# An attention half inside a gated feed-forward stage: VectorE's order of maximum, cast, division and gates, and a mask added by TensorE

### What is the reference?

```python
# x: (4, 4096, 1024); 16 heads of 64; keys from a stride-3 convolution (1,366 of them)
x = x + layernorm(attention(layernorm(x)))          # softmax(q k / 8 + mask * -1e9) v, then Wo
h = silu(x1 @ w1.T * w1_s) * (x1 @ w2.T * w2_s)     # x1 = layernorm(x); 1024 -> 4096, "gated" layer
h = gelu(h @ h1.T * h1_s)                           # 4096 -> 4096
h = gelu(h @ h2.T * h2_s)                           # 4096 -> 4096
x = x + layernorm(h @ w3.T * w3_s)                  # 4096 -> 1024
```

### What was edited?

In a gated half unit VectorE's program went: mask addition and maximum, first gate, cast, division (reciprocal and multiplication), second gate. It now goes: maximum, cast, division, first gate, second gate. This holds for both halves; the second has no maximum and no division. For the first 30 attention steps of the second half, VectorE's mask addition is left out, and TensorE adds the mask into `ps_b` by a matmul of the identity with the mask columns, accumulated on the scores. The other 98 steps keep the addition on VectorE.

```diff
--- before.py
+++ after.py
@@ -143,6 +143,7 @@
 
 NF = 176
 B0 = 2
+MASK_PE = 30
 LAG = 2
 WO_AT = 136
 LOADS = [("a", n) for n in range(28)]
@@ -707,8 +708,9 @@
                     v.wait_ge(s_exp, i - 3)
                 if i == 0:
                     v.wait_ge(s_expa, 128)
-                ordered(v.tensor_tensor(ps_b[:, m0:w], ps_b[:, m0:w], maskb[:, MASK_AT[kind]:MASK_AT[kind] + mw],
-                                        ALU.add))
+                if i >= MASK_PE:
+                    ordered(v.tensor_tensor(ps_b[:, m0:w], ps_b[:, m0:w], maskb[:, MASK_AT[kind]:MASK_AT[kind] + mw],
+                                            ALU.add))
                 v.tensor_reduce(att[:, i % 4:i % 4 + 1], ps_b[:, 0:w], AX.X, ALU.max, negate=True).then_inc(s_max, 1)
 
             def normalise_b(i):
@@ -800,16 +802,15 @@
                 for hs in range(160):
                     if ch == 0 and B0 < hs <= B0 + 128:
                         row_max_b(hs - B0 - 1)
-                    if hs < 32:
-                        gate(ch, 2 * hs)
-                        if ch and hs < 4:
-                            y_sums(0, 2 * hs)
                     for p in range(cast_end(NF * ch + hs - 1) if ch + hs else POS[("f", 4)],
                                    cast_end(NF * ch + hs)):
                         cast(p)
                     if ch == 0 and B0 < hs <= B0 + 128:
                         normalise_b(hs - B0 - 1)
                     if hs < 32:
+                        gate(ch, 2 * hs)
+                        if ch and hs < 4:
+                            y_sums(0, 2 * hs)
                         gate(ch, 2 * hs + 1)
                         if ch and hs < 4:
                             y_sums(0, 2 * hs + 1)
@@ -1202,10 +1203,19 @@
                     t.wait_ge(s_oeva, 16)
                 else:
                     t.wait_ge(s_exp, i)
+                kind = _kind(8 + jj)
+                m0, on_pe = w - MASK_W[kind], i < MASK_PE
                 for c0 in range(0, w, 512):
                     c1 = min(w, c0 + 512)
                     ins = t.matmul(ps_b[:, c0:c1], qb[k][hh * 64:hh * 64 + 64, jj * 128:(jj + 1) * 128],
-                                   kb[k][hh * 64:hh * 64 + 64, c0:c1], start=True, stop=True)
+                                   kb[k][hh * 64:hh * 64 + 64, c0:c1], start=True, stop=not on_pe or c1 <= m0)
+                if on_pe:
+                    for c0 in range(0, w, 512):
+                        a, b = max(c0, m0), min(w, c0 + 512)
+                        if a < b:
+                            ins = t.matmul(ps_b[:, a:b], ident[:, :],
+                                           maskb[:, MASK_AT[kind] + a - m0:MASK_AT[kind] + b - m0],
+                                           start=False, stop=True)
                 ins.then_inc(s_s, 1)
 
             def times_v_b(i):
```

### What does the profiler show before the change?

How to read it: one execution, slowest core, us unless ns; L and a number is a source line. 1 busy time by engine, 2 the same in 40 slices (tenths; PEclk the granted TensorE clock), 3 DMA queues, 4 the chain that set the end, 5 groups by cost and what they waited for, 6 DMA issues and landing times.

```text
span 3260.4 us, 42063 instructions; the slowest of 8 cores (3243.4 to 3260.4 us)
## 1 busy us (share of the span) xinstructions
PE 3017.6 (93%) x15375; PEld 1418.6 (44%) x15640; DVE 1144.1 (35%) x1738; ACT 1100.4 (34%) x1645; POOL 215.5 (7%) x259
## 2 busy tenths in 40 slices
PE   3788776888899999999999999999999999999997
PEld 2544353333444444444444444444444444444443
DVE  4335534444544444444433323543111111111113
ACT  3235534355555555555543420321011110111002
POOL 1123123000000000000001100200000000000002
PEclk9899888999999999999999999999999999999999
DMA  7836665555666576666556655744444444444452
GB/s 214 266 104 143 126 185 163 169 142 152 151 176 169 177 178 167 177 179 167 164 178 229 208 187 148 239 174 169 151 149 151 154 155 155 155 155 152 148 198 102
DMA packets 305529, 548.50 MB, mean 168 GB/s; under 512 B 231280, under 2 KB 232432, under 8 KB 256176
## 3 DMA queue, kind: packets, MB, share of 16 engines
q1 hardware_dynamic: 292368, 510.13, 52.0%
q0 software_dynamic: 12960, 35.67, 3.5%
HBM read 458.16 MB, written 33.03 MB: 151 GB/s over the span
## 4 chain that ended last, share of the span: by engine, by line
PE 79%; DVE 6%; DMA 5%; ACT 4%; issue 4%; SPq 0%; DVEq 0%; ACTq 0%; POOL 0%; POOLq 0%
PE pf L1281 54%; PE pf L1260 7%; PE pf L1304 6%; PE po_b L1220 2%; DMA stage<-aw 2%; PE ps_b L1207 2%; PE pf L1097 2%; PE pr L1141 1%; DVE ring L632 1%; PE pg L1159 1%; DVE att L712 1%; PE pg L1132 1%; ACT pb L974 1%; ACT L993 1%; DVE att L687 1%
## 5 line engine op out<-in xcount | busy, mean ns | idle before, releaser
L1281 PE MATMUL pf<-hsl,ring 128*128 128x512 bf16 x4001 | 888.6, 380 | 7.1 <-issue 1.6
L1281 PE MATMUL pf<-csl,ring 128*128 128x512 bf16 x4008 | 886.5, 380 | 5.1 <-issue 0.8
L632 DVE CAST ring<-stage 128x2048 bf16<-128x2048 f32 x352 | 428.3, 1236 | 928.1 <-PE pf L1281 781.3
L1281 PEld LDWEIGHTS pf<-csl,ring 128*128 128x128 bf16 x4096 | 396.9, 98 | 487.9 <-issue 12.3
L1281 PEld LDWEIGHTS pf<-hsl,ring 128*128 128x128 bf16 x4096 | 394.7, 98 | 492.6 <-issue 23.6
L1260 PE MATMUL pf<-x2T,ring 128*128 128x512 bf16 x2002 | 456.8, 387 | 28.1 <-DVE hsl L775 17.8
L1260 PEld LDWEIGHTS pf<-x2T,ring 128*128 128x128 bf16 x2048 | 200.5, 99 | 281.7 <-issue 55.2
L974 ACT ACT_TABLE_LOAD x128 | 164.2, 1283 | 238.1 <-DVE att L712 238.1
L1003 ACT ACTIVATE hsl<-pf,scales 128x512 bf16<-128x512 f32 x128 | 87.8, 687 | 453.5 <-PE pf L1281 452.9
L1003 ACT ACT_TABLE_LOAD x116 | 148.8, 1283 | 247.8 <-PE pf L1281 247.4
L1304 PE MATMUL pf<-ring,hsl 128*128 128x512 bf16 x1003 | 220.2, 379 | 1.1
(11 more groups left out here) (123 smaller groups left out, 1762.6 us busy)
## 6 DMA issues: line engine op xcount, KB each, us to landing
stage<-fw SPq DMA_DIRECT2D x352, 1024.0 KB, 6.4
stage<-aw SPq DMA_DIRECT2D x32, 1024.0 KB, 7.8
lx<-x_kv SPq DMA_DIRECT2D x33, 512.0 KB, 5.9
xresa<-x_own SPq DMA_DIRECT2D x8, 512.0 KB, 5.1
xp_d<-xresa POOLq DMA_DIRECT2D x8, 512.0 KB, 3.4
xresb<-x_own SPq DMA_DIRECT2D x8, 512.0 KB, 7.2
xp_d<-xresb POOLq DMA_DIRECT2D x8, 512.0 KB, 4.0
xra<-xp_d SPq DMA_DIRECT2D x8, 512.0 KB, 9.8
```

The lines of the kernel that those rows point to most:

```text
L632: v.tensor_copy(dst, stage[p % 2][:, :]).then_inc(s_cast, 1)
L1281: ins = t.matmul(pf[2 * (m % 2) + th][:, :], cut(wt, k, 128), src[:, k * 1024 + th * 512:k * 1024 + th * 512 + 512], start=(k == 0), stop= ...
```

### How fast was the old version?

| | before |
|---|---|
| median of 3 runs | 3264.29 us (lowest 3261.27) |
| the profiled execution | 3262.06 us, span of its slowest core 3260.4 us |
| busy in the span | PE 93%, DVE 35%, ACT 34%, POOL 7% |
| PE in 560 to 600 us of the span | 31.56 of 40 us, granted clock 0.85 |
| PE in 600 to 640 us, 640 to 680 us, 760 to 800 us | 34.60, 33.88, 33.78 of 40 us |
| PE in 920 to 960 us | 39.69 of 40 us |
| mean of one, DVE | row maximum 1308 ns, mask addition 331 ns, cast 1236 ns, gate 749 ns |
| mean of one, ACT | exponential 1180 ns, SiLU 686 ns, each table load 1283 ns |
| ScalarE's idle time, 560 to 850 us, ended by DVE's row maximum | 113.4 us in 27 waits |
| PE's, 600 to 850 us, ended by the transposing DMA | 22.4 us in 16 waits |

### What was predicted before the run?

The VectorE-ScalarE loop bounds gated attention half units before, TensorE (about 8.3 us) after. A 38 us gain less about 4 and 2 us at the start nets 32 us, giving 3231 us, 80% range 3219 to 3248.

### Did it help?

Faster: a run takes 1.0% less time than it did.

The changed kernel takes 0.9895 of the time of before, 95% interval 0.9878 to 0.9911, about 34 us less; the profiled execution took 3231.77 us, with a span of 3230.1 us on its slowest core (core 4; core 6 before).

What follows compares the result with a forecast made beforehand.

Steps and rivals of the forecast that it cites:

- the forecast's mechanism: Gated half units with attention: a 10.02 us loop through VectorE and ScalarE is the limit; cast, division and mask addition leave it.
- 8.3 forecast: Gated half units 4 to 32: TensorE becomes the limit at about 8.3 us each, 8.17 plus about 0.13 for mask matmuls.
- 38 forecast: Gated half units 4 to 32: 28 times 1.37 us, 38 us gained.
- The forecast's 7.8: Remaining loop through VectorE and ScalarE: 7.2 us by the table's means, about 7.8 with hand-overs, under TensorE's time.
- The forecast's way to a slower time: Division waits for the exponential ahead of both gates, keeping the loop as long as before; with added costs, 3274 us.
- The mask's move: Mask addition leaves the VectorE and ScalarE loop; its matmuls add about 0.13 us to TensorE's half unit.
- The transposing DMA's waits: Gated stage: the earlier division sends the transposing DMA off sooner, so its waits should go.
- The cost at the start: First gate behind waiting casts: about 4 us uncovered from tile 4's cast, about 2 us in half unit 2.
- that the second half shouldn't change: Second half: VectorE has slack there, so no change in time.
- 32 predicted: Net gain after the start's cost, 32 us; all that follows is bound by TensorE, so the end moves as much.

### Why was the prediction right?

It said 3231 us (3219 to 3248); the changed kernel took 3226.73 and 3231.77 us, 0.9895 of before.

**The main cause: the cast and the division left the loop that set the half unit.** That was the forecast's mechanism, and it holds. Before, VectorE and ScalarE passed one half unit after another in a chain of maximum, exponential, SiLU, first gate, cast, division, second gate, mask, next maximum: 10.02 us where the scores have 1,280 columns, while TensorE takes 8.39 in the changed kernel (8.16 to 8.31 without the mask's matmuls). VectorE stood idle for 4.95 us ahead of the first gate and then did the cast and the division with ScalarE waiting. Now the cast runs beside ScalarE's first table load and the division beside its second, and TensorE is the limit: 28 half units went from 9.67 to 8.24 us each (8.3 forecast), 40 us in all (38 forecast), on the slowest cores of the two profiles. The loop's links came out as they were read from the trace: with only the mask addition taken out 9.62 us, with mask and division out and the cast left in 8.89, with mask and cast out and the division left in 8.49. In the changed kernel ScalarE waits 0.55 us for TensorE's piece in a half unit of 8.39, so the loop itself would take about 7.84. The forecast's 7.8 isn't the same quantity: it was added up from means over all widths, and at 1,280 columns the maximum and the exponential take 0.33 us more than these means (1.49 and 1.33 against 1.308 and 1.180 us), so by these widths it was some 0.3 us too long. Nothing hung on it, as TensorE's time is longer. The forecast's way to a slower time, that the division, which waits for the exponential, holds the gates back, didn't come: the division ends at 707.11 us, and the first gate waits another 1.18 us for the SiLU.

**Which of the two moves mattered.** The gated stage took 314.3 us before and 278.0 with the full change. With the division put back behind the first gate and the cast left early it took 278.9; with the cast put back and the division left early 296.2. The cast put back costs twice, since the engine that issues DMAs does so in its program's order and has a later tile's load ahead of the transposing DMA: with the cast late, that load waits for the cast and the DMA waits behind the load. With the DMA put ahead of the load the same late cast gave 285.6 us. So 7.6 us of its 18.2 are the loop's and 10.6 the queue's. The prediction didn't see the queue; neither before nor in the changed kernel does it play this part, as the cast is done before the division in both. The loop's part isn't the cast's alone, then: beside a mask on TensorE, the early cast without the early division gives 35.4 of the 36.3 us, and the early division without the early cast, with the DMA ahead of the load, 28.7. The two don't add up, because TensorE's time is a floor under the loop. The cast's new place with both the mask and the division as before wasn't tried.

**The mask's move gave nothing beside the new order.** It was counted as a part of the loop that leaves. With the mask addition back on VectorE and only the order changed, the stage took 276.9 us, 1.1 less than with the mask on TensorE, and TensorE had no waits from 600 to 850 us: the loop with the addition is still no longer than TensorE's time, and TensorE is spared the extra matmuls. With the mask alone moved, the stage got 8.4 us shorter on the four cores that could be read, and the one time was 3259.16 us.

**The transposing DMA's waits were mostly a symptom.** That they would go was right: 22.4 us of TensorE's waits before, none after. They didn't set the half unit: with the cast back in the loop and the DMA sent off 0.45 us behind the division, TensorE had none of these waits, and a half unit still took 8.88 us; with the cast early and the division late, the DMA left 2.7 us later than in the changed kernel, and TensorE had none either. Before, they cost a little all the same: the half units that took longer than the shortest with as many columns add up to 1.4 to 5.7 us on a core, 3.3 on average, an upper bound, roughly, of what these waits added to the loop.

**The cost at the start was right.** The first gate now stands behind a cast that waits 9.13 us for the transposed input, and in half unit 2 behind a cast that waits for a piece of its own half unit. 6 us were predicted; with the first gate put back ahead of the cast in half units 0 and 2 alone the stage was 5.5 us shorter.

**One step was wrong: that the second half shouldn't change.** VectorE was said to have slack there; but half unit 2 of the second half has the same dependency as that of the first: its cast waits for the second piece of that half unit, and the first gate stood ahead of that cast before. In the changed kernel TensorE waits 2.21 us for it at 2014 us, and the stretch of the second half grew from 1326.0 to 1328.9 us, the mean of eight cores; with the first gate put back ahead of the cast in half units 0 and 2 it was 1326.6. What offsets a part of it was also not forecast: the first two half units behind the gated stage take 16.76 instead of 18.88 us, and the layers behind the stage 1.6 us less on average.

**The sum.** Stage 314.3 to 278.0, less 36.3 us (32 predicted); the layers behind it less 1.6; the second half more 2.9: 35.0 us less, as the ratio says (0.0105 of 3264 is 34). Behind the stage TensorE is busy nearly throughout (595.9 of the 600 us from 1200 to 1800 us, before and after), so the end moved by what the stage gained. That the total came within 3 us of the 32 forecast is in part an offset: the stage gained 4.3 us more and the layers behind it 1.6, and the second half lost 2.9.

### What carries over to other kernels?

In an engine's in-order program, put work that is due at any time during a half unit (a cast for a later tile) where the engine waits for another one anyway, and not between two links of the loop that the others wait for; the trace gives the loop's links as differences between starts of consecutive instructions, and here they added and subtracted to within 0.01 us. Links stand in for each other: once the loop is shorter than TensorE's time, taking out one more brings nothing (the mask here). Then go through the first rounds by hand in every stage that shares the program: an operation moved ahead brings its own waits along, and those of the start-up aren't those of the steady state. The program of the engine that issues DMAs ran in order here as well: a load that waited for a late cast held back a transposing DMA that had been ready for 3.6 us (709.46 to 713.10 us).

### What was not expected of the hardware?

- TensorE's clock behind a stop. Behind the wait of 10.68 us at the start, the granted clock was 0.50 (the 1.2 GHz level) for the 5.6 us that follow, and 1.00 in the 5.3 us after those, so the stop cost more than its length. In half unit 2 of the second half cores 1 and 4 had the same wait of 2.21 us, but it did not cost them the same: on core 4 the granted clock fell to 0.64 in the 4.7 us behind it and its second half took 1329.9 us; on core 1 it stayed at 1.00 from 1990 to 2030 us and the second half took 1328.3 us. The 2.3 us between 1326.0 before and 1328.3 are about the wait; the lower clock cost core 4 another 1.6 us.
- Changing ScalarE's table cost 1.29 us from the load's start to the exponential's (703.48 to 704.77 us), with no gap. The Trainium skill, "ScalarE: Activation LUTs", section "What ACT_TABLE_LOAD costs", gives about 1283 ns for the load, with which the trace agrees, and about 1380 ns more for a drain, which isn't seen here. By that page the two changes of a half unit would add 2.76 us to the loop, an estimate of 10.6 us, and TensorE could not have become the limit at 8.39; the measurement decides.
- VectorE did not let a ready operation pass one that waits, which the forecast had counted on: the first gate's input, a SiLU finished by 571.13 us (570.44 and 0.69), lay ready until the cast ahead of it had its input and was done, and the gate started at 582.25. The Trainium skill, "PSUM — Partial Sum Buffer", section "Engine vs sequencer instructions", says that the queues of ScalarE, VectorE and GpSimd are strictly first in, first out; the trace agrees.
